# A two-layer language tower on one core: loads, expert biases and the last combination rearranged

## The diff under test

- Embedding: the loads of the MLP's weights and all later ones wait until the first four gathers of token rows have landed. VectorE takes the LayerNorm statistics of h here, not in the next stage.
- Query/key/value: ScalarE computes the deviation ahead of its copy of the weights. The 12 loads of the first stack are issued two by two between the stores of the second half, not in one run ahead of them. GpSimd's 16 additions of b_proj to h move into the first attention, two in each of its 8 rounds. In layer 1 the statistics of the second half are taken here.
- Experts: the biases are loaded once, broadcast to 128 partitions; VectorE adds them (a new 128x512 addition from PSUM to SBUF per slot, and the copy of the result turned into an addition) and reads the slot's expert number into a register itself. The sigmoid reads the sum. TensorE's two bias products per slot are gone. In routing both halves' LayerNorms come ahead of the router scores, the 32 row comparisons are 4 of eight times the size, and one list is made by GpSimd.
- Combination: two buffers, so all reads are issued at once. VectorE does the first half as before; for the second half ScalarE scales the rows and GpSimd adds them.

```diff
@@ -134,6 +137,7 @@
                 def _(sp):
                     sp.dma_start(ids_sb[:], ids).then_inc(w_in["ids"], 16)
                     sp.dma_start(w1t_sb[:], w1_tok).then_inc(w_in["tok"], 16)
+                    sp.wait_ge(gathered[3], 16)
                     sp.dma_start(raw_w1[:], w1).then_inc(w_in["mlp"], 16)
                     sp.dma_start(raw_w2[:], w2).then_inc(w_in["mlp"], 16)
...
@@ -219,6 +223,9 @@
                     for n, (sg, w) in enumerate(both):
                         dve.wait_ge(eff_done, 1 + (HC + KC if n else HC))
                         nc.vector.tensor_tensor(sg[:], w[:], sg[:], ALU.subtract).then_inc(eff_done, 1)
+                    for t in range(NT):
+                        dve.wait_ge(h_ready, 1 + t + 1)
+                        nc.vector.bn_stats(stats[:, t, :], h[:, t, :]).then_inc(st_done, 1)
                     for n in range(len(W_BLOCKS) // 4):
 
...
@@ -369,9 +387,9 @@
                             nc.vector.scalar_tensor_tensor(rest[:, u % 4, :], ps[:, 4 + u % 2, :], factor(u),
                                                            splits[:, u % 4, 0, :], ALU.mult,
                                                            ALU.subtract).then_inc(qk_r, 1)
-                    ln_vector(dve, n0, 0, xn, known=(layer == 1))
+                    ln_vector(dve, n0, 0, xn)
                     ln_low_parts(dve, n0, x_hl, 0)
-                    ln_vector(dve, n0 + 1, 1, xn, known=(layer == 1))
+                    ln_vector(dve, n0 + 1, 1, xn, known=(layer == 0))
                     remainders(0)
                     ln_low_parts(dve, n0 + 1, x_hl, 1)
...
@@ -390,10 +408,6 @@
                             pool.wait_ge(qk_mid, 1 + NF * m + u + 1)
                             nc.gpsimd.tensor_tensor(splits[:, u % 4, 2, :], rest[:, u % 4, :], splits[:, u % 4, 1, :],
                                                     ALU.subtract).then_inc(qk_lo, 1)
-                    if layer == 0:
-                        pool.wait_ge(w_in["rest"], 1 + 16 * 8)
-                        for t in range(NT):
-                            nc.gpsimd.tensor_tensor(h[:, t, :], h[:, t, :], bproj_sb[:], ALU.add).then_inc(res_bias, 1)
 
...
@@ -414,14 +428,14 @@
                             act.wait_ge(v_ps, 1 + TB * (m0 + b) + t + 1)
                             nc.scalar.activation(v_all[:, t, b * D:(b + 1) * D], ps[:, 6 + t % 2, 0:D],
                                                  ACT.Copy).then_inc(v_done, 1)
+                    ln_deviation(act, n0, 0)
                     if layer == 0:
                         act.wait_ge(w_in["qkv0"], 1 + 16)
                     else:
                         act.wait_ge(w_in["rest"], 1 + 16 * 8)
                     nc.scalar.activation(w_hl[0][:], wqkv_sb[layer][:], ACT.Copy).then_inc(wq_hi, 1)
-                    ln_deviation(act, n0)
                     transposed(0)
-                    ln_deviation(act, n0 + 1)
+                    ln_deviation(act, n0 + 1, 1)
                     qk_high(0)
                     transposed(1)
...
@@ -467,11 +481,15 @@
                             dst = scratch[layer, qk, :, b * D + f * P:b * D + (f + 1) * P, c * 512:(c + 1) * 512]
                             sp.dma_start(dst.rearrange("r p t -> p r t"),
                                          splits[:, u % 4, :, :]).then_inc(qk_out[u % 4], 16)
-                        for x in range(4):
-                            sp.wait_ge(qk_out[x], 1 + 16 * NF // 4 * (m + 1))
-                        if b == 0:
-
-                            load_stack(sp, layer, 0, 0, stacks)
+                            if b == 0:
+                                continue
+
+                            if u == 0:
+                                for x in range(4):
+                                    sp.wait_ge(qk_out[x], 1 + 16 * (NF // 4 * m + (1 if x == 0 else 0)))
+                            load_stack(sp, layer, 0, 0, stacks, STACK_ROWS[2 * u:2 * u + 2])
+                    for x in range(4):
+                        sp.wait_ge(qk_out[x], 1 + 16 * NF // 4 * (m + 1))
 
 
...
@@ -709,6 +724,12 @@
 
                             pool.wait_ge(pv_done, 1 + NS * it)
                             copy_values(it + 2, (i + 2) % 3, vg, v_all)
+                        if s in (13, 16):
+                            t = 2 * it + (s - 13) // 3
+                            nc.gpsimd.tensor_tensor(h[:, bass.ds(t, 1), :], h[:, bass.ds(t, 1), :],
+                                                    bproj_sb[:].rearrange("p (o d) -> p o d", o=1),
+                                                    ALU.add).then_inc(res_bias, 1)
+                    pool.wait_ge(w_in["rest"], 1 + 16 * 8)
                     over_groups(pool, 3, TAIL, step)
 
...
+                sig, a_sb = slot_buf(8 * KC * P, KC * P), slot_buf(10 * KC * P, KC * P)
+                sx, sa = (slot_buf(n * KC * P, KC * P).rearrange("p b (k r) -> p b k r", k=KC) for n in (12, 14))
+                back_sb = [xT[:].rearrange("p k (t r) -> p (k t r)", r=P).rearrange("p (n k d) -> p n k d", n=TB, k=2),
+                           ew[:].rearrange("p e c -> p (e c)")[:, 0:TB * 2 * D].rearrange("p (n k d) -> p n k d",
+                                                                                        n=TB, k=2)]
...
                     for n in range(RING):
                         sp.wait_ge(put[n], 16 * len(range(n, NSLOT, RING)))
-                    for t in range(NT):
-                        if t >= TB:
-                            sp.wait_ge(comb_done, 1 + 2 * (t - TB + 1))
-                        sp.dma_start(back_sb[:, t % TB, :, :],
-                                     y_rows[0:2 * TOK, :].rearrange("(k t p) d -> t p k d", k=2, p=P)[t, :, :, :]
-                                     ).then_inc(back[t % TB], 16)
+                    rows_of = y_rows[0:2 * TOK, :].rearrange("(k n p) d -> k p n d", k=2, p=P)
+                    for x in range(TB // 2):
+                        for b in range(B):
+                            for k in range(2):
+                                sp.dma_start(back_sb[b][:, 2 * x:2 * x + 2, k, :],
+                                             rows_of[k, :, b * TB + 2 * x:b * TB + 2 * x + 2, :]
+                                             ).then_inc(back[b * TB // 2 + x], 16)
...
@@ -943,6 +959,15 @@
                         if s + RING - 1 < NSLOT:
                             gather(s + RING - 1)
                         scatter(s)
+                    for t in range(TB + 1):
+                        if t < TB:
+                            pool.wait_ge(row_scaled, 1 + 2 * t + 2)
+                            nc.gpsimd.tensor_tensor(h[:, TB + t, :], h[:, TB + t, :], back_sb[1][:, t, 0, :],
+                                                    ALU.add).then_inc(row_first, 1)
+                        if t >= 1:
+                            pool.wait_ge(row_first, 1 + t)
+                            nc.gpsimd.tensor_tensor(h[:, TB + t - 1, :], h[:, TB + t - 1, :], back_sb[1][:, t - 1, 1, :],
+                                                    ALU.add).then_inc(row_second, 1)
 
                 @block.vector
...
@@ -1003,11 +1030,10 @@
                         tk(p_slot[:]).to_broadcast((P, NTK, NS_)), ALU.is_equal))
                     nc.vector.tensor_scalar(lists[:, :, 0, :], in_slot[:], lane_no[:], None,
                                             ALU.mult).then_inc(col_done, 1)
-                    nc.vector.tensor_tensor(lists[:, :, 1, :], in_slot[:], tk(list_no[:]).to_broadcast((P, NTK, NS_)),
-                                            ALU.mult).then_inc(col_done, 1)
-                    for n in range(NTK):
-                        nc.vector.tensor_scalar(in_row[:, n, :], row_no[:], p_row[:, n:n + 1], None,
-                                                ALU.is_equal).then_inc(row_hot, 1)
+                    for n in range(0, NTK, 8):
+                        nc.vector.tensor_tensor(
+                            in_row[:, n:n + 8, :], row_no[:].rearrange("p (o r) -> p o r", o=1).to_broadcast((P, 8, P)),
+                            tk(p_row[:, n:n + 8]).to_broadcast((P, 8, P)), ALU.is_equal).then_inc(row_hot, 1)
                     step(nc.vector.tensor_tensor(ends[:], first[:], slots[:], ALU.add))
                     step(nc.vector.tensor_tensor(
...
 
-                    def hidden(s):
+                    def hidden(s, e):
                         buf = s % 2
-                        dve.wait_ge(sig_done, 1 + s + 1)
+                        dve.wait_ge(gu_ps, 1 + s + 1)
+                        if s >= 2:
+                            dve.wait_ge(clip_done, 1 + s - 1)
+                        nc.vector.tensor_tensor(gu_b[:, buf:buf + 1, :], ps[:, buf:buf + 1, :],
+                                                eb[:, bass.ds(e, 1), 0:2 * KC * P], ALU.add).then_inc(gub_done, 1)
+                        dve.wait_ge(gub_done, 1 + s + 1)
                         if s >= 2:
```

(108 more changed lines are left out.)

44 lines of the change are left out of this document (16 added, 28 removed).

## The computation

```python
h = tok(x)                                   # W0[x] @ W1, masked, times 16; 2 x 1024 tokens, width 256
h = h + attn0(layernorm(h))                  # 16 heads, p = softplus(scores)**2, causal, sum-normalised
                                             # projection adds b_proj
h = h + experts(layernorm(h))                # see below
h = h + attn1(layernorm(h))                  # 16 heads, causal softmax
h = h + mlp(layernorm(h))                    # binarised w1, w2, exact gelu

def experts(h):                              # 8 experts, top 2
    vals, idx = top_k(h @ router_w.T + router_b, 2)
    cw = sum(one_hot(idx, 8) * softmax(vals)[..., None], axis=1)
    out = 0
    for e in range(8):
        g = h @ gate_up_w[e].T + gate_up_b[e]
        gate, up = g[:, ::2], g[:, 1::2]
        a = clip(gate, -7, 7) * sigmoid(1.702 * gate) * (clip(up, -7, 7) + 1)
        out = out + (a @ down_w[e].T + down_b[e]) * cw[:, e:e + 1]
    return out
```

## The kernel as it stood

| what | value |
|---|---|
| median of 3 runs | 1266.4 us (1262.88 to 1273.22) |
| the profiled execution: its time, its span | 1266.37 us, 1264.6 us |
| busy in the span: PE, DVE, ACT, POOL | 989.1, 822.9, 649.8, 492.7 us |
| 0 to 63 us (embedding): PE, DVE, POOL busy | 43.26, 27.06, 25.45 us |
| 63 to 136 us (query/key/value, layer 0): the same | 47.71, 29.41, 43.94 us |
| 136 to 520 us (attention, layer 0): the same | 275.43, 347.10, 280.10 us |
| 520 to 585 us (projection, routing): the same | 41.79, 38.92, 10.50 us |
| 585 to 726 us (the 39 slots): the same | 139.97, 72.86, 67.21 us |
| 726 to 766 us (combination, first LayerNorm): the same | 5.44, 28.09, 5.35 us |
| 766 to 843 us (query/key/value, layer 1, and the first maxima): the same | 60.12, 40.06, 42.71 us |
| one clip of the slots (L1038, 128x512 from PSUM), mean | 0.691 us |
| one GpSimd addition of 128x256 (L1440), mean | 0.934 us |

### Its profile

The page is one execution under the profiler, slowest core; times in us unless marked ns, Lnnn a source line. Parts: engine busy times, 40 slices in busy tenths (PEclk is TensorE's granted clock), DMA queues, the critical chain, the costliest instruction groups (busy, mean ns, idle before and its releaser), DMA issues. The chain is left out here.

```text
span 1264.6 us, 17955 instructions
## 1 busy us (share of the span) xinstructions
PE 989.1 (78%) x5745; PEld 526.9 (42%) x5745; DVE 822.9 (65%) x1513; ACT 649.8 (51%) x868; POOL 492.7 (39%) x403
## 2 busy tenths in 40 slices
PE   4867576777677777767999908779888988887999
PEld 4756112222222221553555506533343343336788
DVE  5372699999999999464455465377676666707422
ACT  1533588888888888222222204215544555563642
POOL 5246877787777777103555414620000000001200
PEclk9978667776776676867999959859999999999999
DMA  7027730330330000061222143852133330000001
GB/s 262 30 70 180 98 52 2 51 51 1 50 50 0 0 1 1 15 254 49 73 72 73 53 141 110 170 72 32 23 49 53 52 47 7 2 1 2 9 26 34
DMA packets 46746, 73.12 MB, mean 58 GB/s; under 512 B 8208, under 2 KB 28944, under 8 KB 46416
## 3 DMA queue, kind: packets, MB, share of 16 engines
q1 hardware_dynamic: 41648, 57.71, 22.1%
q0 software_dynamic: 5024, 14.42, 3.7%
HBM read 49.99 MB, written 21.89 MB: 57 GB/s over the span
## 5 line engine op out<-in xcount | busy, mean ns | idle before, releaser
L520 PE MATMUL ps<-stacks 96*128 96x512 bf16 (+7 forms) x768 | 240.0, 387 | 114.6 <-DVE soft_probs L692 96.6
L707 POOL TENSOR_TENSOR soft_probs<-soft_probs 128x1024 f32<-128x1024 f32 (+2 forms) x160 | 274.5, 1722 | 91.9 <-DVE soft_probs L692 91.8
L1343 DVE TENSOR_REDUCE mx<-ps 128x1 f32<-128x512 f32 (+3 forms) x384 | 186.1, 548 | 69.6 <-PE ps L1280 56.1
L1326 ACT ACTIVATE probs<-ps 128x1024 f32<-128x1024 f32 (+2 forms) x160 | 147.4, 937 | 152.6 <-PE ps L524 88.6
L520 PEld LDWEIGHTS ps<-stacks 96*128 96x128 bf16 (+1 forms) x768 | 74.5, 107 | 291.9 <-DVE soft_probs L692 188.3
L682 DVE TENSOR_SCALAR soft<-ps 128x1024 f32<-128x1024 f32 (+2 forms) x160 | 177.0, 1107 | 20.0 <-PE ps L524 16.2
L692 DVE TENSOR_TENSOR soft_probs<-ps,soft 128x1024 f32<-128x1024 f32 (+2 forms) x160 | 177.8, 1111 | 17.1 <-ACT soft L671 16.9
L669 ACT ACTIVATE soft<-soft 128x1024 f32<-128x1024 f32 (+2 forms) x160 | 154.7, 967 | 51.6 <-DVE soft L682 48.7
L671 ACT ACTIVATE soft<-soft 128x1024 f32<-128x1024 f32 (+2 forms) x160 | 155.4, 972 | 5.1
L1277 PE MATMUL ps<-stacks 96*128 96x512 bf16 (+3 forms) x384 | 112.9, 353 | 21.0 <-DVE mx L1343 18.1
L544 PE MATMUL ps<-soft_probs,vg 128*32 128x512 f32 (+3 forms) x768 | 120.3, 711 | 9.8 <-POOL soft_probs L707 5.1
(11 more groups left out here) (199 smaller groups left out, 1469.2 us busy)
## 6 DMA issues: line engine op xcount, KB each, us to landing
stacks<-qk_parts SPq DMA_DIRECT2D x192, 128.0 KB, 5.9
qk_parts<-splits SPq DMA_DIRECT2D x32, 384.0 KB, 2.5
ew<-in_expert_w SPq DMA_DIRECT2D x8, 768.0 KB, 8.5
ffn_xT<-y_rows SPq DMA_DIRECT2D x16, 256.0 KB, 4.6
raw_w<-in_w SPq DMA_DIRECT2D x2, 1024.0 KB, 7.4
x_rows<-ffn_xn SPq DMA_DIRECT2D x2, 1024.0 KB, 5.6
out<-h SPq DMA_DIRECT2D x16, 128.0 KB, 1.7
wqkv_sb<-in_wqkv SPq DMA_DIRECT2D x2, 768.0 KB, 13.9
```

The costliest lines, as they stand in the source:

```text
L520: last = nc.tensor.matmul(ps[:, first_bank + bank, col:col + cols], stack[0:rows_, 1, j, i * P:(i + 1) * P], stack[0:rows_, 0, j, q0:q0 + ...
L707: nc.gpsimd.tensor_tensor(pr, pr, pr, ALU.mult).then_inc(sq_done, 1)
L1326: nc.scalar.activation(filled(probs[:, s % NP], s), filled(ps[:, 2 * (s % 2):2 * (s % 2) + 2, :], s), ACT.Exp).then_inc(p_done, 1)
L1343: nc.vector.reduce_max(dst, ps[:, MAX_BANKS[w % 3], 0:keys], AX.X).then_inc(am_done, 1)
```

## Measured

The kernel now needs 3.2% less time.

The kernel after takes 1226.77 us (median of 4 executions, 1226.34 to 1229.20) against 1266.87 us before (median of 4, 1262.88 to 1273.22): a ratio of 0.9678 with a 95% interval of 0.9645 to 0.9711, or 40 us less. The profiled execution took 1226.58 us, its span is 1224.8 us, 39.8 us under the span of before.

The account below looks back on a forecast made before the run. No single engine bounds the kernel where the change acts, TensorE the slots; 14 + 4 + 5 + 9 - 2 + 3 + 9 + 3 = 45 us gained gives 1221 us, between 1207 and 1240 us 8 times in 10.

Parts of the forecast that it names:

- Slots: Expert slots: dropping TensorE's two bias products, 0.42 us per slot, gives back 16 us over 39 slots, counted as 14 us.
- allowance of 2 us for VectorE: Expert slots: VectorE's in-order chain and register read leave little slack, so 14 us were counted and not 16.
- The strongest case for the other side: Slots: VectorE's register read stalls, 3.6 to 5 us per slot, 55 us lost, kernel 1290 us; slower by over 1%: 0.03.
- Sharing the combination: Before layer 1: halving VectorE's combination of about 20 us leaves GpSimd's 16 additions as new end, 9 us gained.
- The bias moved into attention 0: Before attention 0: GpSimd's b_proj additions move into an attention with GpSimd time free, 9 us gained, perhaps 2 lost to contention.
- Order of the stack loads: Query/key/value stages: the store waiting behind the stack loads, 7.6 us in layer 1, gets shorter; same bytes must pass, 3 us.
- Statistics taken earlier: Layer-0 stage: the statistics, 2.7 us for each half, leave the critical start, 5 us gained with the second half's.
- Start and routing: Start: token rows no longer share queues with MLP weights, 4 us gained; routing gives 2 to 3, summed as 3.

## Review

### Why the prediction was right, and which of its steps were wrong

The prediction said 1221 us, between 1207 and 1240; measured were 1226.8 us, 40 us less than before. The direction and the total held. The main cause is the slots: the two bias products that TensorE no longer does give 24.2 of the 40 us. With these two products put back as pure work (rows of zeros, with VectorE still adding the biases) a slot took 3.64 us again and not 3.02, and the 39 slots took 153.1 us, as before the change, and not 129.1. The granted clock in the slots was 0.99 to 1.00 in all three kernels.

That the total came so near its 45 us is in part luck: one step had the wrong sign and was 13 us too good, and the slots and the ends of the two query/key/value stages were about 10 and 5 us better than said.

- **Slots, 14 us said (16 from the rows, less 2 for VectorE), 24.2 measured.** The mechanism was right, TensorE's row of instructions sets the slot; the term was too small twice. The 0.42 us per slot counted only the distances between the starts of the two products and what followed each. Their removal also shortened the distance in front of the first and behind the second, by 0.1 us each: 0.62 us per slot. And the allowance of 2 us for VectorE was not needed: with the addition and its register read it still waited 0.56 us per slot for TensorE, helped by its clip, which fell from 0.69 to 0.43 us once it read SBUF. The strongest case for the other side, a register read that stalls VectorE to 5 us per slot, did not occur: the read took 0.30 us.
- **Sharing the combination, 9 us said, 4.2 us lost.** This is the step that was wrong. It took GpSimd's 16 additions of 0.9 us as the new end in place of VectorE's 20 us, and no time behind them. Even in its own terms that gives 20 less 14.4, 5.6 us and not 9. The additions did take 14 us, but they began only 8.5 us after the last scatter, when the rows had been read and scaled, so GpSimd ended 22.7 us after that scatter where VectorE had ended 24.9 us after it: 2.2 us won. Then GpSimd, now the last to leave the block, needed 6.69 us to leave it after its gathers and scatters, where 0.3 us had passed behind VectorE: 6.4 us lost. The stretch from the last scatter to the next stage went from 25.1 to 29.3 us. GpSimd's exit is an instruction, DRAIN, that ends 6.4 to 6.5 us behind GpSimd's last work; before the change it ran too, under VectorE's 20 us. With VectorE combining alone the idle time was gone and the kernel took 1222.8 us. With a block boundary between slots and combination the 6.69 us stood in front, partly over the landing of the reads, the stage behind followed 0.31 us after the last addition, and the kernel took 1220.4 us. GpSimd also slowed VectorE beside it, from 0.99 to 1.47 us for a pair of combinations. The Trainium skill, "GPSIMD Engine Reference", section "1. Specifications", has GpSimd's SBUF interfaces shared with VectorE, with contention for VectorE's instructions with two SBUF inputs; a combination has two, and the two durations agree.
- **The bias moved into attention 0, 9 us less 2 of contention said: 6.5 us, and no contention that shows.** Put back alone, GpSimd's additions of the bias made the stretch from the second half's first product to attention 0 30.4 us long and not 23.9; the kernel's median was 1232.2 us. Attention 0 took 378.8 us without them and 378.3 to 381.2 with them inside. The 9 us were near to right for this change by itself: in the kernel before every engine but GpSimd had ended by 125.9 us, and attention 0 began at 134.25 us, an estimate of 8.0 us. But the new order of the loads moved the end of GpSimd's other work 4 us forward and the stage's last other end only about 2.6 us, so the two changes overlap and their sizes do not add.
- **Order of the stack loads, 3 us said, about 9 in the two layers.** In layer 1, where nothing else of the stage's second half changed, the stretch from its first product to attention 1 took 23.0 and not 27.8 us. In layer 0, 4.1 of the 10.6 us are left for the order, or 2.6 us if the bias is given its 8.0. The argument that the same bytes must pass anyway forgot that the wait of 6.9 and 7.6 us for a store stopped ScalarE, VectorE, TensorE and GpSimd too, and that the rest of their work came behind it. This division is read from the traces; the order was not undone by itself.
- **Statistics taken earlier, 5 us said, about 3.4 in layer 0.** The second half's gave 3.2 us. The first half's 2.7 us brought 0.2, the stretch to the first product going from 11.3 to 11.1 us. The step took them to be on the critical start, and they hardly were: in layer 1 of the kernel before, where they had been taken already, the stretch took 11.3 us as well, with ScalarE's copy of the weights and its table load in front. After the change ScalarE's table load of 1.28 us now stood bare, and VectorE's eight normalisations took 5.78 us and not 3.52, as GpSimd's subtraction of the weights (3.5 us) now fell wholly beside them. This account is read from the timelines and was not tried. In layer 1 the second half's statistics came back into the stage and cost 2.5 us, which the sum had left out.
- **Start and routing, 4 and 3 us said: 2.6 and 4.0.** The token rows did come 3.3 us earlier, and the embedding's last product 4 us; VectorE's statistics of the last tile then held the transposes of the MLP's weights for 1.9 us. In the four runs with one part changed back or moved, this hold was 0.2 to 1.0 us, and the stage began 3.3 to 4.5 us earlier than before, not 2.6.

The 2.4 us that attention 1 and what follows took longer, and the 0.4 us each in attention 0 and its projection, are within what these stretches differ by from one execution to the next (447.7 to 454.8 us, 378.3 to 381.2 us, and 57.9 to 59.1 us for projection and routing, with the same code).

### What to carry to other kernels

Before work is given to an engine in order to end a stage sooner, look at what that engine still has to do on leaving the stage, and at who gets slower beside it: here the relieved engine was not the last any more, the helper was, and its exit was longer than the help. Price an instruction on the limiting engine by the period of the loop with and without it, not by the distance to its neighbour: the two tiny products cost 0.62 us a slot where that distance said 0.42. Side work belongs where its engine waits for another one, as the 16 additions in the attention, which cost nothing that shows there.

### What the runs showed of the hardware that was not expected

- GpSimd took 6.69 us to leave a block in which it had issued gathers and scatters: behind the last addition with the change (707.80 to 714.49 us), behind it again with the two products put back as zeros (728.49 to 735.18), and behind the last scatter with a block boundary between slots and combination (685.09 to 691.78). A block without such transfers was left in 0.31 us.
- The time is an instruction of GpSimd's named DRAIN, which no busy time counts. At the end of the experts' block it ended 6.4 to 6.5 us behind GpSimd's last work in all six kernels, whether that was a scatter or 14 us of additions after it; without gathers and scatters in the block, 0.1 us behind it. In the block of the embedding, where 16 gathers are GpSimd's last work, it ended 8.1 to 9.1 us behind them in the five kernels with the change and 3.7 us in the one before, under the work of others; so 6.4 us is the figure of one block and not of all.
- A product of 3 rows by 128 columns, streaming 512 and 256 columns, cost 0.32 and 0.30 us in TensorE's row, about 0.1 us each more than the distance from its start to the next start.
- A register read by VectorE in every slot took 0.30 us (median of 39) and held nothing up: of VectorE's 35.8 us of idle time in front of the five instructions of the slots, 29.3 us end with TensorE, and of the 29.6 us in front of the addition that uses the number read only 0.3 do not.
